# Two chained fills ahead of each key gather, and query tiles 5 and 6 moved to 0/1 products

**Profiler page.** One profiled execution on the slowest core, in us unless ns is written; L12 is line 12 of the kernel. 1 busy time (PEld: TensorE's weight loads), 2 busy tenths in 40 slices (PEclk: granted clock), 3 DMA queues, 4 the chain that ended last, 5 costly groups with the idle time before them and its releaser, 6 DMA issues.

```text
span 943.7 us, 17728 instructions
## 1 busy us (share of the span) xinstructions
PE 845.1 (90%) x5742; PEld 492.4 (52%) x5742; DVE 678.4 (72%) x1979; ACT 508.1 (54%) x1463; POOL 493.1 (52%) x738
## 2 busy tenths in 40 slices
PE   5879899999999999999999987788989986989784
PEld 3335455565555565656565644455549432535352
DVE  1879799788699898999899876412222389586863
ACT  4455666654568778887887743434432243334130
POOL 4510038878857777777777777777400524201210
PEclk9757899999999999999999977757598999989897
DMA  7410122222101111111111111191025200000000
GB/s 240 76 22 1 30 44 55 50 53 50 35 20 27 28 24 27 29 22 29 27 29 24 28 23 29 23 245 31 22 82 155 57 10 0 1 11 1 12 12 11
DMA packets 59642, 39.98 MB, mean 42 GB/s; under 512 B 27072, under 2 KB 51360, under 8 KB 59424
## 3 DMA queue, kind: packets, MB, share of 16 engines
q1 hardware_dynamic: 44064, 23.40, 9.5%
q0 software_dynamic: 12800, 14.15, 7.9%
q10 hardware_dynamic: 2688, 1.31, 0.5%
HBM read 33.31 MB, written 5.55 MB: 41 GB/s over the span
## 4 chain that ended last, share of the span: by engine, by line
PE 52%; POOL 14%; DVE 12%; issue 10%; ACT 7%; DMA 3%; SPq 0%; DVEq 0%; POOLq 0%; ACTq 0%
POOL G L621 8%; PE psK L745 6%; PE psI L655 6%; PE psK L641 3%; PE psS L1753 3%; PE psP L807 3%; ACT R L903 2%; PE psP L814 2%; PE psS L781 2%; PE psP L796 2%; PE psS L784 2%; PE psK L733 2%; DVE G L1971 2%; POOL w_first L621 2%; POOL spacer L620 2%
## 5 line engine op out<-in xcount | busy, mean ns | idle before, releaser
L621 POOL DMA_INDIRECT G<-key_rows,idx x284 | 285.1, 1004 | 187.4 <-DVEq L1142 87.1
L655 PE MATMUL psI<-kiT,qiT 64*128 64x512 f32 (+5 forms) x320 | 92.4, 599 | 17.4 <-ACT R L903 17.0
L999 ACT ACTIVATE PR<-PR,rinv 128x208 f32<-128x208 f32 x128 | 58.8, 459 | 78.1 <-DVE rinv L1319 77.7
L641 PE MATMUL psK<-cst 128*128 128x512 bf16 x315 | 96.4, 418 | 0.0
L1031 ACT ACTIVATE PT<-psP 128x256 f32<-128x256 f32 x128 | 48.2, 376 | 83.7 <-PE psP L814 81.5
L1115 DVE SCALAR_TENSOR_TENSOR SC<-R,w_i,SC 128x512 f32<-128x512 f32 (+5 forms) x120 | 77.6, 647 | 5.9 <-ACT R L903 3.1
L1145 DVE MAX8 top<-SC 128x8 f32<-128x128 f32 (+15 forms) x64 | 78.5, 1226 | 2.3
L903 ACT ACTIVATE R<-psI 128x512 f32<-128x512 f32 (+5 forms) x160 | 73.3, 510 | 12.2 <-PE psI L655 10.5
L1147 DVE FIND_INDEX8 idxf<-top,SC 128x8 uint32<-128x128 f32 (+15 forms) x64 | 78.2, 1222 | 0.0
L1259 DVE TENSOR_TENSOR G<-G,rank_tab 128x256 f32<-128x256 f32 x75 | 30.9, 413 | 60.9 <-DMA G<-key_rows,idx 60.8
L1548 POOL TENSOR_SCALAR rstd<-mv 128x4 f32<-128x4 f32 x12 | 3.1, 256 | 129.2 <-DVE mv L1944 129.2
(11 more groups left out here) (348 smaller groups left out, 1900.3 us busy)
## 6 DMA issues: line engine op xcount, KB each, us to landing
G<-key_rows,idx POOLq DMA_INDIRECT x284, 2.5
rtmp<-idx_rows SPq DMA_DIRECT2D x32, 128.0 KB, 3.2
xslots<-zrow SPq DMA_DIRECT2D x4, 320.0 KB, 9.2
SC<-xslots SPq DMA_DIRECT2D x8, 160.0 KB, 3.1
yslots<-SC ACTq DMA_DIRECT2D x8, 160.0 KB, 2.8
V<-val_rows SPq DMA_DIRECT2D x15, 80.0 KB
xr<-in_x SPq DMA_DIRECT2D x1, 1024.0 KB, 9.1
qiT<-in_w_gate SPq DMA_DIRECT2D x4, 256.0 KB, 4.6
```

The costliest lines, as they stand in the source:

```text
L621: pool.indirect_dma_start(ring[o % RING][:, g % GPB, DR:], None, key_rows, bass.IndirectOffsetOnAxis(ap=idx[:, t, g:g + 1], axis=0),).then ...
L641: pe.matmul(ps[:, :].rearrange("p (a n) -> p a n", a=2), warm_w, warm_x, start=True, stop=True, skip_group_check=True)
L655: pe.matmul(psI[i][:, 0:w], lhs, kiT[64 * i:64 * i + 64, CH * c:CH * c + w], start=True, stop=True).then_inc(s["i_mm"], 1)
```

**Timings so far.**

| what | value |
|---|---|
| median of 3 runs | 942.27 us (941.81 to 942.81) |
| the profiled execution: its own time | 945.52 us |
| its span | 943.7 us |
| PE / DVE / ACT / POOL busy | 90% / 72% / 54% / 52% |
| gathers (L621) / fills (L620) | 368 / 276 |
| mean of a gather / of a fill | 1004 ns (into G) / 171 ns |
| chain that ended last, by engine | PE 52%, POOL 14%, DVE 12%, issue 10%, ACT 7%, DMA 3% |
| Pool busy, and its instructions, from 630 to 670 us | 30.12 us, 47 |
| the same from 670 to 710 us | 5.17 us, 8 |
| output projection of a tile on the chain (L824): 364.33, 397.38 us | two tiles in a row, 33.05 us apart |

**Reference program.**

```python
s_i = relu(einsum('bthd,bsd->bths', q_i, k_i))
I = einsum('bths,h->bts', s_i, idx_w)
I = where(local, inf, I); I = where(causal, -inf, I)   # local: the last LW = 64 keys
_, idx = top_k(I, 96)
key_c = (c_kv @ W_uk)[bi, idx]; value = (c_kv @ W_uv)[bi, idx]
key_r = pope(( x @ W_kr)[bi, idx], angles of the rank in idx)
scores = (q_c . key_c + q_r . key_r) * scale
out = softmax(scores) @ value
```

**Change tried.** ONE_HOT gains tiles 5 and 6, so their 64 gathers go, and 304 stay (16 of tile 0, and 32 each of tiles 7 to 15). The one fill ahead of three in four gathers becomes two, one after the other, ahead of each: 608 in place of 276. The scatter of a finished tile moves from six to seven tiles behind. There is one more 0/1 buffer (7), two x1 buffers in place of four, and some scratch tiles move.

```diff
-ONE_HOT = (1, 2, 3, 4)
+ONE_HOT = (1, 2, 3, 4, 5, 6)
-NVS, NOH = 7, 6
+NVS, NOH = 7, 7
-LAG_SCATTER = 6
+LAG_SCATTER = 7
...
-        x1 = sb("x1", [P, 4, D])
+        x1 = sb("x1", [P, 2, D])
...
-                            if g % GPB:
+                            for _ in range(2):
                                 link(pool.memset(spacer[:, :], 0.0))
                             pool.indirect_dma_start(
                                 ring[o % RING][:, g % GPB, DR:], None, key_rows,
...
-                    if t >= 4:
-                        dve.wait_ge(s["x1d"], t - 3)
-                        dve.wait_ge(s["x1_cp"], t - 3)
+                    if t >= 2:
+                        dve.wait_ge(s["x1d"], t - 1)
+                        dve.wait_ge(s["x1_cp"], t - 1)
```

More of the change, by code:

```diff
@@ L366, in program @@
         one_hot = [tab[:, :, :, :].rearrange("p a t f -> p (a t f)")[:, CH // 2 * i:CH // 2 * (i + 1)].bitcast(BF16)
-                   for i in range(NOH)]
+                   for i in range(NOH - 1)]
+        one_hot += [sb("one_hot_last", [P, CH // 2])[:, :].bitcast(BF16)]
         idx_all = [rtmp[:, i, :, :].rearrange("p t f -> p (t f)").bitcast(F16) for i in range(2)]
@@ L370, in program @@
         kmu_flat = kmu[:, :, :].rearrange("p t f -> p (t f)")
+        key_lo = sb("key_lo", [P, parts])
         key_part = [v.bitcast(BF16).rearrange("p (t n) -> p t n", t=KTM) for v in
-                    (kmu_flat[:, 0:parts], kmu_flat[:, parts:2 * parts], zrow[:, 0:parts])]
+                    (kmu_flat[:, 0:parts], zrow[:, 0:parts], key_lo[:, :])]
         rank_t = zrow[:, parts:parts + NSEL]
-        key_rest = zrow[:, parts + NSEL:parts + NSEL + KTM * (DR + CKV)].rearrange("p (t n) -> p t n", t=KTM)
-        idx_half = [zrow[:, 5 * P - NSEL // 2 * (i + 1):5 * P - NSEL // 2 * i].bitcast(F16)
+        key_rest = qt[:, :, :, :].rearrange("p a h f -> p (a h f)")[:, 0:KTM * (DR + CKV)].rearrange(
+            "p (t n) -> p t n", t=KTM)
+        idx_half = [kmu_flat[:, parts + NSEL // 2 * i:parts + NSEL // 2 * (i + 1)].bitcast(F16)
                     for i in range(len(ONE_HOT))]
@@ L831, in x1_transpose @@
                     pe.wait_ge(s["x1_n"], t + 1)
-                    pe.transpose(PX, x1[:, t % 4, :], ident).then_inc(s["x1_t"], 1)
+                    pe.transpose(PX, x1[:, t % 2, :], ident).then_inc(s["x1_t"], 1)
                 def router(t):
@@ L1052, in x1_copy @@
                     act.wait_ge(s["x1_n"], t + 1)
-                    act.activation(xr[:, t, :], x1[:, t % 4, :], ACT.Copy, scale=2.0).then_inc(s["x1d"], 1)
+                    act.activation(xr[:, t, :], x1[:, t % 2, :], ACT.Copy, scale=2.0).then_inc(s["x1d"], 1)
                     act.wait_ge(s["x1_t"], t + 1)
@@ L1332, in normalize @@
                     dve.wait_ge(s["ln_a"], 2 * t + 2)
-                    if t >= 4:
-                        dve.wait_ge(s["x1d"], t - 3)
-                        dve.wait_ge(s["x1_cp"], t - 3)
-                    dve.tensor_scalar(x1[:, t % 4, :], xa[:, :], mv[:, 0, 0:1], lnv[:, 1, 0:1], ALU.subtract,
+                    if t >= 2:
+                        dve.wait_ge(s["x1d"], t - 1)
+                        dve.wait_ge(s["x1_cp"], t - 1)
+                    dve.tensor_scalar(x1[:, t % 2, :], xa[:, :], mv[:, 0, 0:1], lnv[:, 1, 0:1], ALU.subtract,
                                       ALU.mult).then_inc(s["x1_n"], 1)
```

**After the run.** New time over old: 1.0905, so slower.

The changed kernel takes 1027.1 us (median, 1024.44 to 1031.04) against 942.48 us for the kernel before, timed beside it. The ratio is 1.0905, with a 95% interval from 1.0882 to 1.0929: slower by 84.6 us. The profiled execution has a span of 1029.1 us, against 943.7 us.

What follows compares the result with a forecast made beforehand. Pool's gathers were taken to bound the first layer: from 373 us seven tiles at 56.4 us end near 768 in place of 675, 93 us more, less some 5 for undisturbed gathers: 942 + 88 = 1030 us, between 990 and 1060.

Steps and rivals of the forecast that it cites:

- Pool bounds, not PE or DVE: First layer: gathers on Pool set its end; before the change the chain runs through Pool around 624 us, gathers until about 675.
- A second chained fill adds 0.24 us: Ahead of each gather: 0.17 us for the fill and 0.07 us of gap; a gather then takes 1.72 us.
- Less Pool work is no gain, since it starts late: Pool's gathers: 523 us in all against 526, but Pool has nothing to do until tile 7.
- Tile 9's indices near 373 us, since the plan takes the products out of the steps' room: Index search: tiles 5 and 6 hold hardly any, so these indices come about step 57 (before: 52), near 373 us.
- A wait of some 60 us: Pool ahead of tile 9: done with tiles 7 and 8 near 310 us, it waits some 60 us for indices.
- The gathers end near 768 in place of 675 us: End of Pool's gathers: from 373 us seven tiles at 56.4 us end near 768, 93 us more.
- What follows the last gather is unchanged, and the gathers gain 5 us with DVE idle: After the gathers nothing changes; gathers that nothing disturbs while DVE idles take some 5 us off the 93.
- The other side, 932 us, if Pool ran ahead: Indices come early enough, Pool runs ahead, PE's steps set the end at a higher clock: about 932 us; chance of faster 0.05.

**Why the prediction was right.**

The forecast was 1030 us (990 to 1060); measured 1027.1 us. **The cause of the 84.6 us is that Pool's gathers set the end of the first layer, and both halves of the change hurt them there: two fills lengthen every tile's gathers from 48.5 to 55.2 us, and taking tiles 5 and 6 from Pool delays the start of its last unbroken run of gathers from 279.50 to 369.48 us, for only one tile less.** Worked out: 89.98 us later, minus one tile of 48.5, plus seven times 6.8, is 89 us at the last gather; the part that follows got 3.6 us shorter. Run by run, against 941.1 us before: the products with one fill 974.6 us, the pair of fills alone 1011.9 us, and the products with no fill at all 943.3 us. The last shows that PE and DVE alone don't bring the loss: with no fills Pool is off the chain, and all but 0.02% to 0.55% is gone. It does not show the products to be free: with them PE reaches its output projection of tile 10 49.5 us late (550.97 against 501.47 us) and catches up only because the kernel before is itself held up, at tiles 11 to 14, by its gathers with one fill; that kernel without any fill was not run. The smaller parts of the change (scatter one tile later, a seventh 0/1 buffer, two x1 buffers, moved scratch tiles) went with the products in each run, and none was tried by itself; DVE's instruction that writes x1 shows no wait for a buffer in the changed kernel.

Point by point:

- *Pool bounds, not PE or DVE.* Right. PE is the busiest engine (88 to 90%), but from 535.67 us to the last gather the chain is Pool's, and Pool does not wait for indices after 369.48.
- *A second chained fill adds 0.24 us.* Measured 0.20 us: the pair takes 0.37 where one took 0.17, and the 0.27 us up to the gather remain. A tile with its scatter was forecast at 56.4 us and takes 55.2.
- *Less Pool work is no gain, since it starts late.* Right, and this is what the totals hide: Pool's busy time fell by 20.5 us while it waited 210.7 us for indices.
- *Tile 9's indices near 373 us, since the plan takes the products out of the steps' room.* They came at 369.48, but that is partly luck: two errors met there and cancelled. I put the end of the search in step 57, and evaluating the plan's code gives 54. The steps up to there lasted longer than I took: tiles 5 and 6 lasted 108 us in place of 105, and already before them the kernel was 8.4 us late (270.24 against 261.88), which I had not counted. With the plan told to leave these products out, Pool's last start moved back to 351.69 us and the time fell to 1018.3 us, so the plan's account is one part of the delay; the longer steps are the other.
- *A wait of some 60 us.* Measured 43.55 us ahead of tile 9 and 8.71 ahead of tile 8. Tile 7 started at 208.85 and tile 8 ended near 325, not 310.
- *The gathers end near 768 in place of 675 us.* Both ends were put too late, by 12 and 8 us: the last gather ends at 756.17 in place of 667.17. The errors cancel in the difference, 93 us forecast and 89.0 measured.
- *What follows the last gather is unchanged, and the gathers gain 5 us with DVE idle.* The mean of the gathers into G after 285 us went from 1000 to 974 ns, so some is there. What follows became 3.6 us shorter; over the four runs and both kernels it was 269 to 277 us, and no run says why.
- *The other side, 932 us, if Pool ran ahead.* It did not come so. Only with all fills left out does Pool no longer set the end; PE and DVE then do, at a mean clock of 0.94 against 0.90, and the time is still 943.3 us.

**What to carry to other kernels.**

An engine that is only half busy can still set the end: look at when its last unbroken run of work begins, how many units are left, and the time of one. Taking work from its front is worth nothing if the first thing left waits for data from another engine; a build-time plan that lays work by estimated room moves those data as well, so ask it for the new arrival of each. A spacer costs what its own row and its wait show, times every unit behind the last wait.

**What the runs showed of the hardware.**

With fills, one gap between fill and gather in each four gathers is 0.56 us in place of 0.27. It begins at 284.00 us in the kernel before, at 297.78 us with the pair of fills alone and at 421.55 us in the changed kernel, and it recurs to the end. By count these are close together: the 116th gather in the first two, the 112th in the third, each the last of the four of its block. So it goes with Pool's place in its program and not with the time. Without fills the gaps seen between 590 and 600 us are all 0.30. What makes it is not settled.

A gather's time on Pool was longer where DVE was busier: a mean of 1033 ns into G between 131 and 223 us in the kernel before, with DVE 88% busy, and 951 ns between 670 and 750 us in the changed one, with DVE 20% busy. The Trainium skill, "SBUF — State Buffer", section "Who interferes with whom", tells of a port pair for which VectorE and GpSimd contend, and says that the loser waits out the other's whole instruction. The rows agree in direction; no run here separates which instructions of DVE do it.

PE's granted clock was low where PE starved. Two stretches of the changed kernel:

```profile
630.00:670.00 40.00, 32.73 (x186) 19.50 (x187) 20.96 (x45) 14.60 (x46) 30.18 (x70) 0.59 0.13 24
670.00:710.00 40.00, 30.39 (x184) 17.25 (x183) 8.14 (x40) 16.97 (x55) 30.37 (x71) 0.63 0.45 111
```

Means of 0.59 and 0.63 lie between the two levels, 1.2 and 2.4 GHz, nearer the lower; PE was waiting in between for DVE's work on gathered rows (20.2 us in all from 430 to 700 us). Without the fills PE had 0.95 from 630 to 670 us, in the kernel before 0.67. Up to the last gather the low clock costs nothing: the chain shows Pool all the while, and the clock is a sign of the wait and not its cause. Just behind it PE is still slow: the output projection of tile 14 takes 2.07 us at 762.44, where that of tile 5 took 1.16; in the kernel before it took 2.07 as well.
